# Attention's products with the values: probabilities stationary, values and ones moving, transposes afterwards

## The edit

- `vpad` (fp32, 16 heads of 128 columns) gives way to `v1`: 17 columns for each key/value head, 16 values and a one. The zeros, their memsets (once at the start, once between the layers, job `rezero`) and the waits for them are gone; one memset writes the ones.
- Job `pv` takes a 128x128 block of `pr` (keys by queries) as the stationary operand and 17 columns of `v1` as the moving one, three such products a head (the fourth block is masked). The result has the queries on the partitions; column 16 is the denominator of the token. One bank holds eight heads in place of four.
- VectorE takes the reciprocal of 16 columns on 128 partitions for each eight heads and multiplies into `aN` (tokens by width).
- A new job `oT`, once a batch: four fp32 transposes of `aN` into one bank, and a copy by VectorE into `aT`. It stands ahead of `pv` of the next batch's first unit, with `op` where it was, behind that `pv`. At the end of layer 0 `oT` takes the place of the last `op`, which moves one step of the loop on; at the end of layer 1 the last `op` moves behind `bg`, the first of the two base products of tile 0.

```diff
--- before.py
+++ after.py
@@ -191,9 +191,11 @@
             if b < B:
                 job("T", L, b, u, banks=[u % 2, u % 2 + 1])
                 beside(L, b, u, True)
+                if u == 1 and b > 0:
+                    job("oT", L, b - 1)
             if g:
                 b2, u2 = (g - 1) // units, (g - 1) % units
-                job("pv", L, b2, u2, banks=[3 + u2 // 2 % 2])
+                job("pv", L, b2, u2, banks=[3 + u2 // 4])
             if b < B:
                 if u == 1 and b > 0:
                     job("op", L, b - 1)
@@ -226,7 +228,7 @@
 
         ring([6, 7])
         L = 1
-        tile(0, [("op", L, 3)], [("ln", L, FFN, 2)], [("xT", L, FFN, 2)])
+        tile(0, [("oT", L, 3)], [("op", L, 3), ("ln", L, FFN, 2)], [("xT", L, FFN, 2)])
         tile(1, [("rt", L, 2), ("sB", 0)], [("ln", L, FFN, 3), ("sB", 1)], [("hs1", 2), ("xT", L, FFN, 3)])
         tile(2, [("rt", L, 3)], [("oh",), ("rk",)], [("sB", 2)])
         tile(3, [("sB", 3)], [("sl",), ("sB", 4)], [("hs1", 3), ("sB", 5)])
@@ -337,6 +339,8 @@
                         for b in (0, 1):
                             job("res", b, banks=[])
                     if n == 0:
+                        job("oT", L, B - 1)
+                    if n == 1:
                         job("op", L, B - 1)
                     if h == 0:
 
@@ -364,7 +368,6 @@
             job("copies", 1, 1, 1, banks=[])
             for b in (2, 3):
                 job("res", b, banks=[])
-            job("rezero", banks=[])
             for b in (2, 3):
                 job("rs", b, banks=[])
         else:
@@ -405,7 +408,7 @@
 
         count_as = (kind, key)
         if kind == "pv":
-            count_as = (kind, key[:2] + (key[2] // 2,))
+            count_as = (kind, key[:2] + (key[2] // 4,))
         if kind in ("da", "dn0"):
             count_as = (kind, key[:1])
         if kind == "yb":
@@ -551,7 +554,8 @@
         lora_rows = nc.dram_tensor("lora_rows_dram", [NT * P * E, XA1], F32).ap()
         acc = nc.dram_tensor("out_sums", [(NT + 1) * P, D], F32).ap()
 
-        vpad, at = carve(arena, 0, (2, TB, NH, P))
+        v1, _ = carve(arena, TB * NH * P, (2, TB, NH, HD + 1))
+        at = 2 * TB * NH * P
         qk_at = at
         qT, at = carve(arena, at, (2, NH, S), BF16)
         kT, at = carve(arena, at, (2, NH, S), BF16)
@@ -562,7 +566,8 @@
         rot, at = carve(arena, at, (2 * NH, HD))
         rot2, at = carve(arena, at, (2, 2 * NH, HD))
         aT, at = carve(arena, at, (2, DC, S))
-        rs, at = carve(arena, at, (S,))
+        aN, _ = carve(arena, TB * NH * P + 2 * TB * NH * (HD + 1), (TB, NH, HD))
+        rs, at = carve(arena, at, (TB, NH // 2))
 
         small["wqkv1"], at = carve(arena, at, (DC, QKV[1]))
         for name in ("msel", "wsel0", "rope", "maskT", "maskQ"):
@@ -639,7 +644,7 @@
         gates_ready = sem("gates_ready")
         wb_loaded = [sem(f"ld_wb1_{e}") for e in range(E)]
         stats_ready, rstd_ready, xn_ready = sem("stats_ready"), sem("rstd_ready"), sem("xn_ready")
-        vpad_ready, mhalf_ready = sem("vpad_ready"), sem("mhalf_ready")
+        ones_ready, mhalf_ready = sem("ones_ready"), sem("mhalf_ready")
         rows_zeroed = sem("rows_zeroed")
         roped = sem("roped")
         parts_ready = sem("parts_ready")
@@ -922,20 +927,33 @@
                     after(pe, "T", (L, b, u))
                     if u == 0:
                         after(pe, "v", (L, b, TB - 1))
-                        pe.wait_ge(vpad_ready, 2)
+                        pe.wait_ge(ones_ready, 1)
                     pu = unit(L, b, u) % 2
                     at0, at1 = (0, 2 * S) if u % 2 == 0 else (S, 0)
                     for i in range(2):
                         h = 2 * u + i
-                        mm(pb[:, 0:S], vpad[:, slot(L, b), 0, h, :], pr[:, pu, at0 + i * S:at0 + (i + 1) * S],
-                           start=u % 2 == 0 and i == 0, stop=False)
-                        last = mm(pb[:, P:S], vpad[:, slot(L, b), 1, h, :],
-                                  pr[:, pu, at1 + i * P:at1 + (i + 1) * P],
-                                  start=False, stop=u % 2 == 1 and i == 1)
+                        for j in range(TB):
+                            n = (j * (NH // 2) + h % (NH // 2)) * (HD + 1)
+                            for kc in range(j + 1):
+                                q = at0 + i * S + j * P if kc == 0 else at1 + i * P
+                                last = mm(pb[:, n:n + HD + 1], pr[:, pu, q:q + P],
+                                          v1[:, slot(L, b), kc, h * NKV[L] // NH, :],
+                                          start=u % 4 == 0 and i == 0 and j == 0,
+                                          stop=u % 4 == 3 and i == 1 and kc == 1, skip_group_check=True)
+                elif kind == "oT":
+                    L, b = key
+                    need(pe, "identf")
+                    after(pe, "pv", (L, b, 1))
+                    for c in range(DC):
+                        for j in range(TB):
+                            last = nc.tensor.transpose(
+                                pb[:, c * S + j * P:c * S + (j + 1) * P],
+                                aN[:, j, :, :].rearrange("p h d -> p (h d)")[:, c * P:(c + 1) * P],
+                                small["identf"][:, :])
                 elif kind == "op":
                     L, b = key
                     need(pe, f"wo{L}")
-                    after(pe, "pv", (L, b, NH // 4 - 1))
+                    after(pe, "oT", (L, b))
                     for j in range(TB):
                         for c in range(DC):
                             last = mm(pb[:, j * D:(j + 1) * D], aT[:, slot(L, b), c, j * P:(j + 1) * P],
@@ -1132,20 +1150,8 @@
                     after_pe(act, kind, key)
                     if j == 0 and b >= 2:
                         after_pe(act, "pv", (L, b - 2, NH // 2 - 1))
-                    if L == 0 and b == 0:
-                        act.wait_ge(vpad_ready, 2)
-                    if L == 1 and b == 1:
-                        act.wait_ge(vpad_ready, 4)
-
-                    v = vpad[:, slot(L, b), j, :, :]
-                    dst = bass.AP(v.tensor, v.offset, [v.ap[0], [4 * P, NH // 4], [P + HD, 4], [1, HD]])
-                    src = pb[:, 0:NKV[L] * HD]
-                    if NKV[L] == NH:
-                        src = src.rearrange("p (g j d) -> p g j d", g=NH // 4, j=4)
-                    else:
-                        src = src.rearrange("p (g d) -> p g d", g=NH // 4).unsqueeze(2)\
-                            .broadcast_to((P, NH // 4, 4, HD))
-                    copy_out(dst, src)
+                    copy_out(v1[:, slot(L, b), j, 0:NKV[L], 0:HD],
+                             pb[:, 0:NKV[L] * HD].rearrange("p (h d) -> p h d", d=HD))
                 elif kind == "stq":
                     L, b, j, i = key
                     after_pe(act, kind, key)
@@ -1194,9 +1200,7 @@
                     copy_out(wT[:, b % 2, :], ptb[0:KROWS, banks[0], 0:S])
                 elif kind == "hs0":
                     h, = key
-                    if h == 0:
-                        after_pe(act, "pv", (0, B - 2, NH // 2 - 1))
-                    else:
+                    if h:
                         after_pe(act, "u", (0, HC0 - 1))
                     for b in (2 * h, 2 * h + 1):
                         after(act, "xT", (0, FFN, b))
@@ -1443,18 +1445,25 @@
                                lambda s: mparts[:, slot(L, b), :, s, :]).then_inc(max_ready, 1)
                 elif kind == "pv":
                     L, b, u = key
-                    if u % 2 == 0:
+                    if u % 4 < 3:
                         continue
-                    g = u // 2
+                    g = u // 4
                     after_pe(dve, kind, key)
                     if L or b or g:
                         dve.wait_ge(done[kind], nth[kind, (L, b, g)])
-                    if b >= 2 and g == 0:
+                    if (L or b) and g == 0:
+                        after_pe(dve, "oT", ((L * B + b - 1) // B, (b - 1) % B))
+                    o = pb[:, 0:TB * NH // 2 * (HD + 1)].rearrange("p (j h d) -> p j h d", j=TB, d=HD + 1)
+                    link(vec.reciprocal(rs[:, :, :], o[:, :, :, HD]))
+                    vec.tensor_tensor(aN[:, :, g * NH // 2:(g + 1) * NH // 2, :], o[:, :, :, 0:HD],
+                                      rs[:, :, :].unsqueeze(3).broadcast_to((P, TB, NH // 2, HD)),
+                                      ALU.mult).then_inc(done[kind], 1)
+                elif kind == "oT":
+                    L, b = key
+                    after_pe(dve, kind, key)
+                    if b >= 2:
                         after_pe(dve, "op", (L, b - 2))
-                    link(vec.reciprocal(rs[0:P // 2, :], pb[P // 2:P, 0:S]))
-                    lo = P // 2 * (g % 2)
-                    vec.tensor_tensor(aT[lo:lo + P // 2, slot(L, b), g // 2, :], pb[0:P // 2, 0:S],
```

(19 more changed lines are left out.)

## The computation

```python
logits = einsum('bhqd,bhkd->bhqk', q, k) / sqrt(16)   # causal mask added
probs = softmax(logits, axis=-1)
out = einsum('bhqk,bhkd->bhqd', probs, v)
out = out.transpose(0, 2, 1, 3).reshape(B, T, 256)
x = x + ga * (out @ c_w.T)
```

## The kernel as it stood

| | |
|---|---|
| time, median of 3 runs | 785.48 us (784.77 to 786.59) |
| the profiled execution | 786.29 us, span 784.2 us |
| TensorE (PE) busy | 693.7 us, 88% of the span |
| VectorE (DVE) busy | 533.3 us, 68% |
| ScalarE (ACT) busy | 324.6 us, 41% |
| GpSimd (POOL) busy | 250.2 us, 32% |
| mean granted TensorE clock | 0.957 of full speed |

### One profiled run, no edit

How to read it: one execution, slowest core, us unless ns; L and a number is a source line. 1 busy time by engine, 2 the same in 40 slices (tenths; PEclk the granted TensorE clock), 3 DMA queues, 4 the chain that set the end, 5 groups by cost and what they waited for, 6 DMA issues and landing times. The chain is left out here.

```text
span 784.2 us, 13093 instructions
## 1 busy us (share of the span) xinstructions
PE 693.7 (88%) x4748; PEld 590.3 (75%) x4748; DVE 533.3 (68%) x1011; ACT 324.6 (41%) x544; POOL 250.2 (32%) x315
## 2 busy tenths in 40 slices
PE   3989999989999899999999999076885999999994
PEld 1548888968887677886888897065775999999993
DVE  5687897686665785686867866046953777777772
ACT  1444533345544437446465531042842333333330
POOL 5231220016443563334324300000012455464541
PEclk9979999999999999999999999568996999999998
DMA  8243000000000000004000002993355455655652
GB/s 290 61 193 144 1 2 1 1 1 1 1 1 1 1 0 2 1 21 183 1 14 2 15 15 72 248 325 142 152 228 187 128 178 145 188 158 165 184 138 68
DMA packets 20967, 71.73 MB, mean 91 GB/s; under 512 B 3622, under 2 KB 9126, under 8 KB 17306
## 3 DMA queue, kind: packets, MB, share of 16 engines
q0 software_dynamic: 7360, 28.64, 12.6%
q1 hardware_dynamic: 11050, 31.12, 10.8%
q10 hardware_dynamic: 2496, 11.14, 5.3%
HBM read 54.12 MB, written 17.83 MB: 92 GB/s over the span
## 5 line engine op out<-in xcount | busy, mean ns | idle before, releaser
L967 PE MATMUL psum<-hT_split,wgu_split 128*128 128x512 f32 x408 | 101.4, 398 | 1.6 <-issue 1.3
L1091 ACT ACTIVATE arena<-psum 96x1024 bf16<-96x1024 bf16 (+5 forms) x96 | 67.9, 738 | 49.2 <-PE psum L857 32.4
L967 PEld LDWEIGHTS psum<-hT_split,wgu_split 128*128 128x128 f32 x408 | 74.8, 188 | 17.4 <-issue 2.4
L1177 ACT ACTIVATE arena<-psum 128x768 f32<-128x768 f32 x64 | 51.7, 808 | 78.1 <-PE psum L918 78.1
L930 PE MATMUL psum<-arena 128*128 128x256 f32 x256 | 78.9, 390 | 1.7 <-ACT arena L1177 1.7
L1723 POOL DMA_INDIRECT lora_rows<-lora_rows_dram,block_lora_row x23 | 23.1, 1004 | 169.6 <-DMA lora_rows_dram<-lora_rows_out 97.6
L1067 PE MATMUL psum<-down_split,hidden_split 128*128 128x256 f32 x483 | 72.9, 291 | 0.0
L1788 POOL TENSOR_TENSOR wgu_split<-expert_weights,wgu_split 128x512 fp32r<-128x512 f32 (+1 forms) x34 | 43.7, 1288 | 89.8 <-ACT wgu_split L1213 89.8
L1454 DVE RECIPROCAL arena<-psum 64x256 f32<-64x256 f32 x32 | 56.3, 1759 | 15.9 <-PE psum L932 15.3
L1433 DVE TENSOR_REDUCE arena<-psum 128x2 f32<-128x512 f32 (+1 forms) x96 | 61.0, 680 | 6.7 <-PE psum L885 6.1
L1067 PEld LDWEIGHTS psum<-down_split,hidden_split 128*128 128x128 f32 x483 | 62.3, 191 | 0.0
(11 more groups left out here) (208 smaller groups left out, 1562.2 us busy)
## 6 DMA issues: line engine op xcount, KB each, us to landing
arena<-in_wb ACTq DMA_DIRECT2D x16, 448.0 KB, 15.3
base_rows_dram<-base_rows_out SPq DMA_DIRECT2D x16, 448.0 KB, 3.5
expert_weights<-in_wgu SPq DMA_DIRECT2D x1, 4224.0 KB, 13.7
lora_rows_dram<-lora_rows_out SPq DMA_DIRECT2D x8, 512.0 KB, 4.0
expert_weights<-in_wmod SPq DMA_DIRECT2D x6, 512.0 KB, 7.1
expert_weights<-in_wd SPq DMA_DIRECT2D x1, 2176.0 KB, 18.5
expert_weights<-in_wbase SPq DMA_DIRECT2D x1, 1792.0 KB, 7.7
arena<-in_wda ACTq DMA_DIRECT2D x1, 1792.0 KB, 33.5
```

The lines of the kernel that those rows point to most:

```text
L967: last = mm(pb, wgs[:, n % 2, w, c, int(kind == "u"), :], hTs[:, d, c, :], start=t == 0, stop=t == len(terms) - 1)
L1091: nc.scalar.activation(dst, src, ACT.Copy).then_inc(done[kind], 1)
L1177: nc.scalar.activation(pr[:, n % 2, :], src, ACT.Exp, scale=SCALE).then_inc(done[kind], 1)
```

## Expected

TensorE was taken to bound the kernel where the change acts. Products 1.6, transposes 4.5, copy waits 2 and the moved projection 1.7, less gains of 4 and 1, summed to +4.8 us: 790.3 us, range 785.0 to 796.0.

## Measured

New time over old: 1.0161, so slower.

| | before | changed |
|---|---|---|
| time, median | 786.04 us (784.77 to 791.99, 4 runs) | 800.45 us (798.74 to 816.7, 4 runs) |
| profiled execution | 786.29 us, span 784.2 us | 798.74 us, span 796.6 us |
| ratio to the kernel before | | 1.0161, 95% interval 1.0095 to 1.0227 |
| mean granted TensorE clock | 0.957 | 0.919 |

The change made the kernel slower by 1.6%. The profiled executions, 12.3 us apart in span, are laid beside each other here. The stages are cut at TensorE's first weight load of each, the pause at ScalarE's issuing of the loads; "half clock" is the time in the stage at which the granted clock was 0.5, that is 1.2 GHz in place of 2.4.

What follows compares the result with a forecast made beforehand.

Steps and rivals of the forecast that it cites:

- transposes: In attention, the new transposes on TensorE: four took 0.56 us at 486.78, so eight batches cost +4.5 us.
- waits for copies: In attention, each projection now waits for a VectorE copy that stands behind reductions: an estimated +2 us.
- the moved projection: End of layer 1: projection behind half the base product and the transposes, delaying the weight loads, less idle time: +1.7 us.
- its granted clock is 1.00: In the two attention stretches, TensorE is idle only 1.7 and 2.7 us and its granted clock is 1.00.
- the new products: Products with the values, in attention: six per pair of heads, 1.33 us against 1.31, +1.6 us over 64 pairs.
- Gain from the lighter VectorE: TensorE's waits: 4 us gained at the last projections and late layer 0 weights, 1 us inside attention.
- The prediction's way to a faster kernel: Lighter VectorE removes some 8.5 us of idle time in and just behind attention, projections never wait: 783 us; faster 0.18.

## Looking back

### Why the prediction was wrong

It forecast 4.8 us more (790.3 us, range 785.0 to 796.0). Measured were 800.45 us against 786.04, 14.4 us more by the medians and 1.6% by the ratio. The size was three times the forecast, outside the range. The direction was right by luck: what decided it wasn't in the sum, and with three of its terms as they were measured (transposes 3.1 us in place of 4.5, waits for copies none in place of 2, the moved projection -5.6 in place of +1.7) the same sum would have forecast a gain.

**The cause.** The main cause of the slower time is TensorE's granted clock. In the attention stretches it was at half for 61.7 us in place of 7.0 (45.6 us of it in layer 1, where it had been 0.0), and the attention of layer 1 took 145.1 us in place of 125.9. That stretch alone grew by 19.2 us, more than the 12.3 us between the two profiled executions; the other stages together gave back about 7. What brings the clock down is that the products with the values move only 17 columns against each 128x128 block of weights. In two kernels alike but for the moving columns, both with two heads in a bank, 17 gave 58.3 us at half clock in layer 1 and 804.8 us in all, 119 gave 3.4 us and 780.7 us, with the same number of products, loads and copies, and the same 1.23 us from the first to the last weight load of a pair of heads at full clock. 51 columns came between them (ratio to the kernel before 0.9985, against 1.0245 and 0.9937). From the first two, 1 us at half clock costs 0.43 us in layer 1, and the executions of the kernel with 51 columns give 0.39. By the first price the 45.6 us in layer 1 come to 19.6 us, an estimate beside the 19.2 us measured. In layer 0 no such cost shows: 16.1 us at half clock in place of 7.0, and the stretch 0.5 us shorter: TensorE's busy time rose by 3.9 us there, and its idle time of 4.4 us went.

**The step that failed: the clock of the old stretches was taken as that of the new ones.** The prediction opened with "its granted clock is 1.00" and carried every duration over at that. It had priced the new products from router products of the same form. That price was right at full clock (1.33 us for a pair foreseen, 1.34 measured), but those four products stand alone among wide ones, last 0.89 us and can't show what a third of the stretch in that form (32 pairs of 1.34 us, 43 us in each layer) does to the clock. The rise in half-clock time, which the sum held at nothing without a reason, is the term that was missing. At half clock the pair took 2.42 us. TensorE's busy share gave no warning: it was 10.00 of 10.00 us ahead of a fall. The Trainium skill, "TensorE: Matmul & The Clock Gate", section "What's actually happening", says that the gate follows how busy the array has been recently. The trace agrees only if busy is not read as the profile's busy share, since it was full on either side of the fall; the kernel with 119 columns shows that here the number of moving columns made the difference.

**Transposes, +4.5 us.** In the changed kernel four take 0.39 us in the midst of attention at full clock, so eight batches cost 3.1 us. I had the price from the pause behind attention, where the first weight load isn't hidden.

**Gain from the lighter VectorE, 4 + 1 us.** TensorE's idle time fell by about as much: in attention of layer 0 from 4.4 us to none, in that of layer 1 from 3.1 to 1.3 us, and the waits priced at 4 us (2.4 us at the last projections, 1.6 us for weights) are gone. But that VectorE did it isn't shown. Both last projections also stand in another place, and a TensorE at half clock has fewer waits to show. In the kernel with 119 columns, where VectorE is lighter too and the clock nearly full, TensorE was idle 2.9 us in layer 1, about as before. VectorE's busy time fell by 59 us (533.3 to 474.1), and hardly any of it was on the path.

**Projections waiting for the copy, +2 us.** None did. Three waits of TensorE are left in the attention of layer 1, 1.3 us in all, and the projection isn't one of them. Only with the last projection of layer 1 put back in its old place, straight behind its transposes, and with 119 columns, did it wait, 0.9 us.

**The moved projection, +1.7 us.** Wrong in sign. Moving it alone made the kernel before 5.6 us faster (779.6 us, ratio 0.992, interval 0.9888 to 0.9952). The loads of the expert weights did begin later, by 1.1 us, and that is all that I had priced. But the first base rows then go to DRAM ahead of the 30 us in which ScalarE only issues loads, and behind it a 6.80 us wait of ScalarE for a row buffer, and TensorE's wait of 7.0 us for the routing, are gone (1.1 us left). I followed the start of the pause and not what it lets through at its end. The term itself was also added up loosely: its parts, 2.44 + 0.56 - 1.2, give 1.8, and the 0.56 us of transposes stood in the 4.5 us already. The prediction's way to a faster kernel, 783 us, left the term out; with it that sum gives 784.8.

**The memset at the start, taken as free.** The first scores came 3.4 us earlier. Two normalizing instructions of VectorE had taken 7.87 us beside GpSimd's 6.92 us memset and take 1.07 us without it. I had looked at what GpSimd itself was awaited for, not at what it held up. With a memset of that size put back, in two parts, they took 4.2 us and attention started 2.4 us later; in the whole time that doesn't show. The Trainium skill, "SBUF — State Buffer", section "SBUF: two separate sides", tells of a port pair shared by VectorE and GpSimd, held by one instruction as a whole while the other is blocked. The trace agrees: the pair ends at 14.87 us, the memset at 14.33.

**What the change is worth without the clock.** With 119 columns and the projection in its old place the kernel took 785.8 us, ratio 1.0002 (0.9987 to 1.0017): nothing. The attention stretches were 1.3 and 2.9 us longer than in the kernel before and began 4.0 us earlier. That holds for two heads in a bank, where TensorE waited 4.4 us for VectorE to empty one; what eight heads in a bank would give at full clock wasn't run.

Not settled: why the clock falls at one time and not at another. With 51 columns the executions of one program spread from 783 to 797 us, and in its profiled one layer 0 had 31.2 us at half clock, twice the 15.8 us with 17 columns. Nor were the products widened in the change's own layout of eight heads to a bank, so that the columns are the cause there is carried over from the layout of two.

### What to carry to other kernels

Before the stationary and the moving operand of a matmul are swapped, ask what will stream. A form with few columns for each weight load may cost the same for one product and still bring down the clock for everything around it, so a price taken from a few such products among wide ones is a price at the neighbours' clock. Where the columns lie hidden behind the weight load, moving the same data several times is nearly free and can be worth it: 24.2 us here against the kernel with 17 columns, though against the original form it only made good the loss.

Read the granted clock of a stretch before its busy share. And test each line of a reordering alone: the best part of this change was one moved job, which alone made the kernel 0.8% faster.

### What the runs showed of the hardware

- The clock fell to half (1.2 GHz) in the midst of stretches in which TensorE was busy 100% of the time by the profile: for 13.6 us at 456.5 us and for 17.1 us at 480.4 us.
- 119 fp32 moving columns cost nearly no more time than 17 behind a 128x128 weight load: twelve loads (six products) started at the same pace, 1.226 us from first to last, and the next other load came 1.332 and 1.285 us after the first. At half clock six products of 17 columns took 2.42 us, 1.8 times the 1.34 us at full clock.
- 1 us at half clock cost 0.43 us in one stretch and 0.39 us over the executions of one kernel, and not 0.5. The 1.08 us that the six products lose in their 2.42 us come to 0.45. It can also vanish in waits: in layer 0 of the changed kernel 9 us more at half clock left the stretch no longer, while 4.4 us of TensorE's idle time went.
- A memset of GpSimd (8192 fp32 words a partition, 6.92 us) stretched two VectorE instructions from 1.07 to 7.87 us, though they share no data.
